# Edge softmax of a graph-attention layer: one shift for all edges, weights applied to the gathered rows by ScalarE

## The chip, the cores and the metric

The kernel runs on one core of a Trainium2 chip, in one launch. The metric is the device time of the whole program in microseconds (us). The kernel before takes 3746.93 us (median of three runs, 3745.76 to 3752.08).

Five engines run side by side, each through its own instruction list in order, and wait for one another by semaphores: PE (TensorE, matrix products into PSUM), DVE (VectorE), ACT (ScalarE), POOL (GpSimd, here the engine that issues the row gathers) and SP (SyncE, which issues plain DMA transfers).

## The reference, cut to what matters

A two-layer graph network over 6250 nodes of 256 features and 106250 edges sorted by target. Each layer adds three terms to its input: a graph convolution, a linear attention ("mix") and a mixture of 8 experts. The change concerns the graph convolution of the second layer, attention over the edges of each target node:

```
h = h_dir * h_mag                       # one 256-wide row per node
scores = h[src] @ a_s + h[tgt] @ a_t    # one number per edge
mx = maximum(segment_max(scores, tgt), -1e9)
ex = exp(scores - mx[tgt])
se = segment_sum(ex, tgt)
agg = segment_sum(h[src] * (ex / (se[tgt] + 1e-10)), tgt)
h_combined = h + agg                    # then mapped to the Poincare ball
```

The term `h[tgt] @ a_t` is the same for all edges of one target.

## The kernel before, in words

Nodes are cut into 50 tiles of 125 (`T`), edges of a tile into 18 chunks (`CH`) of 128 edges, one edge per partition. Two tiles (u = 0 and 1) make a pair; there are 25 pairs. Matrices are float32.

The program is a row of blocks. The ones that matter here: the first layer (several blocks, to 2055 us), a short block that forms the softmax over all nodes for the mix (from 2061 us), and the second layer's loop over pairs (from 2131 us to the end). Body j of that last loop runs the experts of pair j, and woven into it the work before the experts for pair j+1 ("front") and the edge work for pair j+2 ("ahead").

The edge work of one tile, in the kernel before:

- POOL, `gather_h` (L1537): copies the tile's 18 index columns (L1543), then issues 18 indirect DMAs (L1546) that bring 128 rows of 258 floats each into `ring[:, u]`: h (256), a one, and the source score `h @ a_s`. It may start once the products of the tile two before have read that half of `ring` (counter `c_agg`).
- DVE, `one_hot` (L2071): a matrix of zeros and ones in float16 that says which of the 125 targets each edge has.
- DVE, `maxima` (L2077): score plus bound (L2081), times the one-hot (L2086), maximum over the 18 chunks (L2090). It waits for the gathered rows.
- PE, `turn_max` (L1860): transposes that; DVE, `shift` (L2093): maximum per target, a few steps on it (L2100 to L2104), and a diagonal matrix (L2106); PE, `shift_row` (L1866): spreads the shift over all partitions.
- ACT, `edge_exp` (L1980): 18 exponentials of 128x125, one per chunk (L1985), with the source score as bias; DVE, `edge_weights` (L2108): times the one-hot (L2111).
- PE, `weighted_sums` (L1871): 18 products of 128x125 weights by 128x257 rows, summed in PSUM (L1876). A float32 product is two matmul records in the trace, so 36 for a tile.
- DVE, `combine` (L2114): divides by the sum of weights (column 256) and adds h.

On PE and ACT the order inside a body is written out by hand. PE: `hidden` of experts 0 and 1 (L1920), `turn_weights` and `expert_biases` (L1905, L1911), `weighted_sums(j+1, 1)`, then for e = 0 to 7 the output product of expert e (L1939) and `hidden(e+2)`; after e = 0 also `mixer` (L1885), after e = 3 `weighted_sums(j+2, 0)` and `turn_x3` (L264), after e = 4 `logits` (L1898). ACT: `copy_weights` (L2016), gelu of experts 0 to 2 (L2025, two instructions each), `edge_exp(j+2, 0)`, `tanh` (L1990), gelu 3 to 5, `normalize_x3` (L1996) and `copy_x3` (L2002), gelu 6 and 7, `router_exp` (L2006), `hand_on` (L2012), `edge_exp(j+2, 1)`. Exp and gelu stand in different function tables, and ACT loads a table (ACT_TABLE_LOAD) on each change.

A block of loops that computes the layer by sweeps over all edges (from L1678 on) is entered only if a flag is set.

Of the kernel before, what the change touches and what calls it, by code (L numbers as in the profile page):

```python
# [21 lines left out]
P = 128  # L22
N = 6250
E = 106250
D = 256
# [22 lines left out]
FAR = 9.0  # L48

# [25 lines left out]
def gps_kernel(nc, a, out):  # L75
    ctx = ExitStack()
    with ctx:
# [67 lines left out]
        flag = sb("flag", [1, 1], I32)  # L145
        ht_all = sb("ht_all", [T, NT])
        iota8 = sb("iota8", [T, EX])
        fl = sb("fl", [P, 4])
        lay = sb("lay", [P, 512])
# [849 lines left out]
        with nc.Block() as block:  # L999
            @block.sync  # L1000
            def _(sp):
# [19 lines left out]
                def store_h(p):  # L1021
                    wait(sp, made, 1)
                    wait(sp, b_h, 3 * (p + 1))
                    sp.dma_start(pair_rows(htab, p), hrow[:, :, :]).then_inc(b_hs, 16)
                    sp.dma_start(pair_rows(hbase_d, p), hrow[:, :, 0:D]).then_inc(b_hs, 16)
# [268 lines left out]
            def _(dve):  # L1294
# [97 lines left out]
                def squares(p):  # L1392
                    wait(dve, b_hr, p + 1)
                    wait(dve, b_h, 3 * p)
# [7 lines left out]
                def scaled_h(p):  # L1402
# [20 lines left out]
                    dve.tensor_tensor(hrow[:, :, D + 1], ext[:, :, 1], smp[:, 3, :], ALU.mult).then_inc(b_h, 1)  # L1423
                    dve.tensor_tensor(hrow[:, :, 0:D], tmpp[:, :, :], col(smp[:, 3, :], D), ALU.mult).then_inc(b_h, 1)
# [64 lines left out]
        c_hk = again(b_seg)  # L1489
        c_V = again(b_cnt)  # L1490
        c_vm = again(b_router)
        c_vT = again(b_mag)
        c_chain = again(b_hn)
        c_dg = again(b_hnTp)
        c_row = again(b_hnT)
# [40 lines left out]
        m_product = sem("m_product")  # L1536
        def gather_h(pool, i):  # L1537
# [12 lines left out]
        with nc.Block() as block:  # L1550
# [18 lines left out]
            def _(dve):  # L1569
                dve.memset(zeros[:, 0:P], 0.0).then_inc(m_copied, 1)  # L1570
                dve.memset(ctxs, 0.0).then_inc(m_copied, 1)
                dve.tensor_reduce(fl[:, 0:1], kT_all[:, :], AX, ALU.max).then_inc(m_max, 1)
# [3 lines left out]
                def body(i):  # L1576
                    for s in range(M_SLOTS):
                        n = M_SLOTS * i + s
                        wait(dve, m_t, n + 1)
                        wait(dve, m_ctx, M_SLOTS * (i - 1) + s + 1)  # L1580
                        dve.tensor_copy(ekT[:, s, :], ps[m_banks[s]][0:T, 0:2 * HID1]).then_inc(m_c, 1)
                body(0)
                with dve.Fori(1, PAIRS // M_SLOTS) as i:
                    body(i)
                dve.wait_ge(m_ctx, PAIRS)
# [28 lines left out]
            def _(pe):  # L1614
# [4 lines left out]
                          skip_group_check=True)  # L1619

# [201 lines left out]
        with nc.Block() as block:  # L1822
# [36 lines left out]
            def _(pe):  # L1859
                def turn_max(i, u):  # L1860
                    t = 2 * i + u
                    wait(pe, c_vm, t + 1)
                    wait(pe, c_E, CH * t)
                    pe.transpose(ps[3][0:T, 0:P], vm[:, u, :], ident[:, :]).then_inc(c_vT, 1)

                def shift_row(i, u):  # L1866

                    wait(pe, c_dg, 2 * i + u + 1)
                    pe.matmul(ps[3][:, P:P + T], ones[0:T, :], dg[:, u, :], start=True, stop=True).then_inc(c_row, 1)  # L1869
# [54 lines left out]
                def body(j, front, post, ahead):  # L1924
# [7 lines left out]
                    for e in range(EX):  # L1932
# [9 lines left out]
                        if e == 0 and ahead:  # L1942
                            turn_max(j + 2, 0)
# [4 lines left out]
                        if e == 0 and ahead:  # L1948
                            shift_row(j + 2, 0)
# [6 lines left out]
                        if e == 4 and ahead:  # L1956
                            turn_max(j + 2, 1)
                        if e == 5 and ahead:
                            shift_row(j + 2, 1)

                turn_max(0, 0)
                shift_row(0, 0)
                turn_max(0, 1)
                weighted_sums(0, 0)
                shift_row(0, 1)
                weighted_sums(0, 1)
                mixer(0)
                turn_x3(0)
                turn_max(1, 0)
                shift_row(1, 0)  # L1970
                logits(0)
                weighted_sums(1, 0)
                turn_max(1, 1)
                shift_row(1, 1)
# [85 lines left out]
            def _(dve):  # L2060
# [16 lines left out]
                def maxima(i, u):  # L2077

                    t = i * 2 + u
                    wait(dve, c_rows[u], 16 * CH * (i + 1))  # L2080
                    dve.tensor_scalar(hk[:, u, :], ring[:, u, :, D + 1], hbound[:, 0:1], None, ALU.add)\  # L2081
                        .then_inc(c_hk, 1)
                    wait(dve, c_hk, t + 1)
                    wait(dve, c_hot, t + 1)
                    wait(dve, c_agg, t - 1)
                    dve.tensor_tensor(big[:, u, :, :], hot[:, u, :, :], col(hk[:, u, :], T), ALU.mult)\  # L2086
                        .then_inc(c_V, 1)
                    wait(dve, c_V, t + 1)
                    wait(dve, c_vT, t - 1)
                    dve.tensor_reduce(vm[:, u, :], big[:, u, :, :].rearrange("p c d -> p d c"), AX, ALU.max)\  # L2090
                        .then_inc(c_vm, 1)

                def shift(i, u):  # L2093

                    t = i * 2 + u
                    step = steps(c_chain, 4 * t)
                    ht = ht_all[:, bass.ds(t, 1)]
                    m, s = sm[:, 0, u:u + 1], sm[:, 1, u:u + 1]
                    wait(dve, c_vT, t + 1)
                    step(dve.tensor_reduce(m, ps[3][0:T, 0:P], AX, ALU.max))  # L2100
                    step(dve.tensor_scalar(s, m, nbound[0:T, 0:1], ht, ALU.add, ALU.add))
                    step(dve.tensor_scalar(s, s, -1e9, ht, ALU.max, ALU.subtract))

                    step(dve.scalar_tensor_tensor(s, m, 0.0, s, ALU.is_gt, ALU.mult))  # L2104
                    wait(dve, c_row, t - 1)
                    dve.tensor_scalar(dg[:, u, :], ident[0:T, 0:T], s, -1.0, ALU.mult, ALU.mult).then_inc(c_dg, 1)  # L2106

                def edge_weights(i, u):  # L2108
                    t = i * 2 + u
                    wait(dve, c_E, CH * (t + 1))  # L2110
                    dve.scalar_tensor_tensor(big[:, u, :, :], big[:, u, :, :], FAR, hot[:, u, :, :],  # L2111
                                             ALU.min, ALU.mult).then_inc(c_P, 1)

                def combine(i):  # L2114
# [121 lines left out]
                def body(j, front, post, ahead):  # L2236
                    keep_weights(j)
                    add_input(j)
                    if ahead:
                        one_hot(j + 2, 0)  # L2240
                        maxima(j + 2, 0)
# [3 lines left out]
                    if ahead:  # L2245
                        shift(j + 2, 0)
# [3 lines left out]
                    if ahead:  # L2250
                        edge_weights(j + 2, 0)
# [6 lines left out]
                    if ahead:  # L2258
                        one_hot(j + 2, 1)
                        maxima(j + 2, 1)  # L2260
# [59 lines left out]
```

## Time and profile before

| | us |
|---|---|
| median of three runs | 3746.93 |
| the profiled execution's span, first to last instruction | 3741.3 |
| median less that span (what lies around it) | 5.6 |
| busy in the span: PE / DVE / POOL / ACT | 3201.7 / 2413.8 / 2120.2 / 1274.6 |

The profile gives a page of totals, groups of instructions by program line, and the instructions of a stretch in order of time. Lines are those of the kernel before. A stage is read by following which wait ends last in it, and not by the engine with the largest total. TensorE's granted clock is given in tenths or as a share of full speed: 1.00 is 2.4 GHz, 0.50 is 1.2 GHz.

### The profile page before, as it was taken

To read this page: it belongs to the slowest core of one execution; us is meant where nothing else is said; L and a number is where in the kernel's file an instruction comes from. 1 tells how busy PE (TensorE), PEld (TensorE's weight loads), DVE (VectorE), ACT (ScalarE), POOL (GpSimd) and SP (SyncE) were. 2 spreads that over 40 slices of the span, in tenths; PEclk is the share of its full clock that TensorE was granted. 3 is DMA by queue.
4 is the path that set the end of the run, shared out by engine and by line. 5 is a ranking of instruction groups with operands and counts; after the bars stand their busy time and mean duration, and the time that the engine had idled before them with its cause. 6 is when DMAs were issued, how large, how long until landed. Compare 5 with 4: busy or idle time off the path is not lost. (4 is left out here: it accounts for less than half of the span.)

```text
span 3741.3 us, 53255 instructions
## 1 busy us (share of the span) xinstructions
PE 3201.7 (86%) x14540; PEld 2607.9 (70%) x14540; DVE 2413.8 (65%) x6254; ACT 1274.6 (34%) x3021; POOL 2120.2 (57%) x2093
## 2 busy tenths in 40 slices
PE   1888379999999999999997657888888888888888
PEld 1444258888888888888886646777777777777777
DVE  2777446565656565656553456787878787878784
ACT  0455023333333333333332123343333333333332
POOL 0222476666666565656530367777777777676760
PEclk7999689999999999999999578999999898989899
DMA  4222333333333333333320323333333333333330
GB/s 141 69 69 71 110 113 102 109 102 107 106 104 108 103 109 100 110 100 111 99 69 25 110 73 101 85 98 90 97 91 97 90 98 91 97 90 95 90 95 9
DMA packets 221505, 349.71 MB, mean 93 GB/s; under 512 B 61646, under 2 KB 163480, under 8 KB 221461
## 3 DMA queue, kind: packets, MB, share of 16 engines
q0 software_dynamic: 86400, 236.97, 22.4%
q1 hardware_dynamic: 135061, 112.22, 10.1%
q8 instruction: 20, 0.33, 0.0%
q14 instruction: 24, 0.20, 0.0%
HBM read 297.80 MB, written 51.25 MB: 93 GB/s over the span
## 5 line engine op out<-in xcount | busy, mean ns | idle before, releaser
L1546 POOL DMA_INDIRECT ring<-htab,idx x900 | 1009.0, 1121 | 267.6 <-issue 267.1
L721 POOL DMA_INDIRECT ring<-xtab,idx x900 | 948.4, 1054 | 270.7 <-issue 270.2
L1250 ACT ACTIVATE h<-ps,bn 128x250 f32<-128x250 f32 x800 | 401.8, 557 | 933.4 <-PE ps L1055 748.9
L1876 PE MATMUL ps<-ring,kT_all 128*125 128x257 f32 x1800 | 437.8, 405 | 48.4 <-DVE kT_all L2111 48.4
L1876 PEld LDWEIGHTS ps<-ring,kT_all 128*125 128x125 f32 x1800 | 360.5, 202 | 121.0 <-DVE kT_all L2111 58.6
L2025 ACT ACTIVATE h<-ps,cols 128x250 f32<-128x250 f32 x400 | 160.7, 468 | 775.4 <-PE ps L1920 774.8
L1939 PE MATMUL ps<-W,h 128*125 128x256 f32 x1600 | 415.7, 409 | 6.1 <-ACT h L2025 6.1
L1920 PE MATMUL ps<-uT,W 128*128 128x250 f32 x1600 | 397.8, 397 | 0.0
L1055 PE MATMUL ps<-h,W 128*128 128x250 f32 x1600 | 372.6, 375 | 18.4 <-ACT h L1250 18.4
L1183 PE MATMUL ps<-Wo,h 128*125 128x256 f32 x1600 | 380.4, 381 | 3.8 <-ACT h L1250 1.2
L1055 PE MATMUL ps<-uT,W 128*128 128x250 f32 x1600 | 379.1, 379 | 1.8 <-ACT h L1250 1.8
L1920 PEld LDWEIGHTS ps<-uT,W 128*128 128x128 f32 x1600 | 327.6, 206 | 46.0
L1939 PEld LDWEIGHTS ps<-W,h 128*125 128x125 f32 x1600 | 315.0, 203 | 63.0 <-ACT h L2025 15.5
L1055 PEld LDWEIGHTS ps<-h,W 128*128 128x128 f32 x1600 | 301.5, 190 | 58.7 <-issue 25.0
L1183 PEld LDWEIGHTS ps<-Wo,h 128*125 128x125 f32 x1600 | 298.0, 187 | 55.6 <-ACT h L1250 13.9
L1055 PEld LDWEIGHTS ps<-uT,W 128*128 128x128 f32 x1600 | 295.2, 191 | 37.3 <-ACT h L1250 2.5
L1378 DVE SCALAR_TENSOR_TENSOR acc<-ps,wE,acc 125x256 f32<-125x256 f32 x300 | 131.1, 478 | 243.0 <-PE ps L1183 242.4
L1543 POOL COPY idx<-srcw 128x18 int32 (+1 forms) x50 | 61.8, 1236 | 370.9 <-PE ps L1876 221.8
L1985 ACT ACTIVATE kT_all<-ps,ring 128x125 f32<-128x125 f32 x900 | 235.6, 420 | 87.0 <-PE ps L1869 87.0
L1068 PE MATMUL ps<-ring,hot 128*125 128x512 f16 x900 | 209.5, 388 | 48.2 <-DVE hots L1305 34.8
L2090 DVE TENSOR_REDUCE lay<-kT_all 128x125 f32<-128x2250 f32 x50 | 217.0, 4340 | 1.7
L1305 DVE TENSOR_REDUCE hots<-hot 128x125 f16<-128x2250 f16 x50 | 216.3, 4327 | 1.7
(308 smaller groups left out, 4172.7 us busy)
## 6 DMA issues: line engine op xcount, KB each, us to landing
ring<-xtab,idx POOLq DMA_INDIRECT x900, 2.8
ring<-htab,idx POOLq DMA_INDIRECT x900
htab<-hrow SPq DMA_DIRECT2D x25, 252.0 KB
nslow_d<-zeros SPq DMA_DIRECT2D x25, 250.0 KB
xin<-in_x SPq DMA_DIRECT2D x50, 125.0 KB
xtab<-ring SPq DMA_DIRECT2D x50, 125.0 KB
xnT_d<-xT SPq DMA_DIRECT2D x50, 125.0 KB, 3.6
base<-nslow_d SPq DMA_DIRECT2D x25, 250.0 KB
```

What stands on the lines that cost most here:

```text
L721: pool.indirect_dma_start(ring16[:, u, c, 0:2 * D], None, xtab, bass.IndirectOffsetOnAxis(ap=idx[:, u, c:c + 1], axis=0)).then_inc(b_rows[ ...
L1055: last = pe.matmul(ps[bank][:, m * D:m * D + TP], w[:, e, k, m * P:m * P + P], rhs[:, k, :], start=(k == 0), stop=(k == KD - 1))
L1068: pe.matmul(ps[u][0:T, :], hot[:, u, c, :], ring16[:, u, c, 0:2 * D], start=(c == 0), stop=(c == CH - 1))
L1183: last = pe.matmul(ps[4 + e % 2][0:T, u * D:u * D + D], h2[:, k, u * T:u * T + T], Wo[:, e, k, :], start=(k == 0), stop=(k == KD - 1))
L1250: act.activation(target[:, m, :], ps[bank][:, m * D:m * D + TP], ACT.Relu, bias=bn[:, layer, 1, 2 * e + m:2 * e + m + 1], scale=bn[:, laye ...
L1305: dve.tensor_reduce(hots[:, u, :], hot[:, u, :, :].rearrange("p c d -> p d c"), AX, ALU.add)\
L1546: pool.indirect_dma_start(ring[:, u, c, :], None, htab, bass.IndirectOffsetOnAxis(ap=idx[:, u, c:c + 1], axis=0)).then_inc(c_rows[u], 16)
L1876: last = pe.matmul(ps[u][0:T, 0:D + 1], big[:, u, c, :], ring[:, u, c, 0:D + 1], start=(c == 0), stop=(c == CH - 1))
L1920: last = pe.matmul(ps[bank][:, m * D:m * D + TP], W1[:, e, k, m * P:m * P + P], uT[:, k, :], start=(k == 0), stop=(k == KD - 1))
L1939: last = pe.matmul(ps[4 + e % 2][0:T, u * D:u * D + D], src[:, k, u * T:u * T + T], W2[:, e, k, :], start=(k == 0), stop=(k == KD - 1))
L1985: act.activation(big[:, u, c, :], ps[3][:, P:P + T], ACT.Exp, bias=ring[:, u, c, D + 1:D + 2]).then_inc(c_E, 1)
L2090: dve.tensor_reduce(vm[:, u, :], big[:, u, :, :].rearrange("p c d -> p d c"), AX, ALU.max)\
```

## The change

The per-target maximum is replaced by one number for all edges: the maximum of all source scores. Since the target's part of the score cancels in the quotient, only the source score is left: the weight of an edge is exp(source score - maximum + 40). ACT computes 18 weights per partition in one instruction and multiplies the gathered rows (and their column of ones) by them in place, with 18 copies of 128x257 that have the weight as scale. The one-hot, now float32, is written by DVE straight into the array that PE reads, and is PE's weight matrix as it stands.

- Gone per tile: `maxima`, `shift`, `edge_weights` on DVE, `turn_max` and `shift_row` on PE, 18 exponentials on ACT.
- New per tile: one exponential of 128x18 and 18 scaled copies on ACT. `edge_exp` now waits for the gathered rows (before, `maxima` did), and `weighted_sums` for both the one-hot and the copies.
- The first layer keeps the source scores in a second array (`hs_all`, one more small DVE instruction per pair). The block between the layers finds the maximum of the scores, and three ends that decide whether the float range suffices: if source scores spread over more than 104, the flag is set and the sweeps run.
- At the loop's start PE runs `mixer(0)` ahead of the first weighted sums.

```diff
-                def turn_max(i, u): ...
-                def shift_row(i, u): ...
                 def weighted_sums(i, u):
                     t = 2 * i + u
+                    wait(pe, c_hot, t + 1)
                     wait(pe, c_P, t + 1)
                     wait(pe, c_hc, t - 1)
...
                 def edge_exp(i, u):
                     t = 2 * i + u
-                    wait(act, c_row, t + 1)
-                    wait(act, c_vm, t + 1)
+                    wait(act, c_rows[u], 16 * CH * (i + 1))
+                    act.activation(hk[:, u, :], ring[:, u, :, D + 1], ACT.Exp, bias=gx[:, 3:4]).then_inc(c_E, 1)
+                    wait(act, c_E, t + 1)
                     for c in range(CH):
-                        act.activation(big[:, u, c, :], ps[3][:, P:P + T], ACT.Exp,
-                                       bias=ring[:, u, c, D + 1:D + 2]).then_inc(c_E, 1)
+                        last = act.activation(ring[:, u, c, 0:D + 1], ring[:, u, c, 0:D + 1], ACT.Copy,
+                                              scale=hk[:, u, c:c + 1])
+                    last.then_inc(c_P, 1)
...
                 def one_hot(i, u):
                     t = i * 2 + u
-                    wait(dve, c_P, t - 1)
-                    dve.tensor_tensor(hot[:, u, :, :], col(relw[:, bass.ds(t * CH, CH)], T),
+                    wait(dve, c_agg, t - 1)
+                    dve.tensor_tensor(big[:, u, :, :], col(relw[:, bass.ds(t * CH, CH)], T),
                                       mid(iota[:, :], CH), ALU.is_equal).then_inc(c_hot, 1)
-                def maxima(i, u): ...
-                def shift(i, u): ...
-                def edge_weights(i, u): ...
...
-                        dve.tensor_scalar(sm[:, 5, u:u + 1], ps[u][0:T, D:D + 1], 1e-10, None, ALU.add).then_inc(c_se, 1)
+                        dve.tensor_scalar(sm[:, 5, u:u + 1], ps[u][0:T, D:D + 1], 1e-37, None, ALU.max).then_inc(c_se, 1)
...
+                e_step(dve.tensor_reduce(ends[:, 0:1], hs_all[:, :], AX, ALU.max))
...
+                e_step(dve.tensor_scalar(gx[:, 3:4], gx[:, 0:1], -1.0, LIFT, ALU.mult, ALU.add))
+                e_step(dve.tensor_tensor(gx[:, 4:5], gx[:, 0:1], gx[:, 1:2], ALU.add))
+                e_step(dve.tensor_scalar(gx[:, 4:5], gx[:, 4:5], SPREAD, None, ALU.is_gt))
...
+                e_step(dve.tensor_copy(flag[:, :], gx[0:1, 6:7]))
```

On ACT, from the copy of the expert weights (`wT`) of a body to the transposed-back input (`uTf`), the order of the kernel before is:

```order
L2016 COPY wT<-ps 8x250
L2025 ACT_TABLE_LOAD
L2025 ACTIVATE h<-ps,cols 128x250 x6
L1985 ACT_TABLE_LOAD
L1985 ACTIVATE kT_all<-ps,ring 128x125 x18
L1990 ACTIVATE sm<-sm 125x2
L2025 ACT_TABLE_LOAD
L2025 ACTIVATE h<-ps,cols 128x250 x6
L1996 ACTIVATE xn<-v_all,nb,rs 125x256 x2
```

The changed kernel has in the same place:

```order
L2030 COPY wT<-ps 8x250
L2039 ACT_TABLE_LOAD
L2039 ACTIVATE h<-ps,cols 128x250 x6
L1995 ACT_TABLE_LOAD
L1995 ACTIVATE hk<-ring,gx 128x18
L1998 ACTIVATE ring<-ring,hk 128x257 x18
L2004 ACTIVATE sm<-sm 125x2
L2039 ACT_TABLE_LOAD
L2039 ACTIVATE h<-ps,cols 128x250 x6
L2010 ACTIVATE xn<-v_all,nb,rs 125x256 x2
```

The place between gelu 2 and `tanh` is the same; the 18 exponentials have become one small exponential and 18 copies of twice the width.

On PE, from the weighted sums of tile u = 1 to the second expert's output product, the order before is (L1864 is `turn_max`, L1869 `shift_row`):

```order
L1911 MATMUL ps<-b,wT 125x256 x2
L1876 MATMUL ps<-ring,kT_all 125x257 x18
L1939 MATMUL ps<-W,h 125x256 x4
L1864 MATMUL ps<-ident,lay 125x128
L1920 MATMUL ps<-uT,W 128x250 x4
L1885 MATMUL ps<-M,xT 125x256 x4
L1869 MATMUL ps<-lay,ones 128x125
```

and in the changed kernel:

```order
L1939 MATMUL ps<-b,wT 125x256 x2
L1904 MATMUL ps<-ring,kT_all 125x257 x18
L1967 MATMUL ps<-W,h 125x256 x4
L1948 MATMUL ps<-uT,W 128x250 x4
L1913 MATMUL ps<-M,xT 125x256 x4
```

The two small matmuls that stood between the expert products, and for which PE waited on DVE, are gone; nothing else moved.

## Rows read from the trace of the kernel before

**Rows 1.** The page's part 1: busy us, share of span, instructions.
```profile
PE 3201.7 (86%) x14540; PEld 2607.9 (70%) x14540; DVE 2413.8 (65%) x6254; ACT 1274.6 (34%) x3021; POOL 2120.2 (57%) x2093
```

**Rows 2.** POOL and DVE in time: start, duration, instruction, [idle before <- releaser].
```profile
2721.39 2.25 POOL L1543 COPY idx<-srcw 128x18 int32 x1 [2.99 <-PE ps L1876]
2752.28 0.24 DVE L2081 TENSOR_SCALAR hk<-ring,hbound 128x18 f32<-128x18 f32 x1 [2.62 <-DMA ring<-htab,idx]
2754.59 0.52 POOL L1543 COPY idx<-srcw 128x18 int32 x1 [4.11 <-PE ps L1876]
```

**Rows 3.** PE in time, one period of the second layer's loop.
```profile
2742.58 1.12 PE L1911 MATMUL ps<-b,wT 8*125 8x256 f32 x4 [0.45 <-ACT wT L2016]
2744.96 9.46 PE L1876 MATMUL ps<-ring,kT_all 128*125 128x257 f32 x36 [1.26 <-DVE kT_all L2111]
2754.26 1.89 PE L1939 MATMUL ps<-W,h 128*125 128x256 f32 x8
2759.56 0.37 PE L1864 MATMUL ps<-ident,lay 128*125 128x128 f32 x1 [3.41 <-DVE lay L2090]
2771.04 1.99 PE L1939 MATMUL ps<-W,h 128*125 128x256 f32 x8 [0.20 <-ACT h L2025]
2774.56 7.98 PE L1876 MATMUL ps<-ring,kT_all 128*125 128x257 f32 x36
2789.49 0.57 PE L1864 MATMUL ps<-ident,lay 128*125 128x128 f32 x1 [2.33 <-DVE lay L2090]
2789.86 3.62 PE L1939 MATMUL ps<-W,h 128*125 128x256 f32 x8
```

**Rows 4.** ACT in time, the same period.
```profile
2734.90 0.83 ACT L2025 ACTIVATE h<-ps,cols 128x250 f32<-128x250 f32 x2 [9.04 <-PE ps L1920]
2742.17 0.36 ACT L2016 COPY wT<-ps 8x250 f32<-8x250 f32 x1
2761.68 0.83 ACT L2025 ACTIVATE h<-ps,cols 128x250 f32<-128x250 f32 x2 [16.29 <-PE ps L1920]
2764.04 4.72 ACT L1985 ACTIVATE kT_all<-ps,ring 128x125 f32<-128x125 f32 x18 [0.22 <-PE ps L1869]
2770.16 1.55 ACT L2025 ACTIVATE h<-ps,cols 128x250 f32<-128x250 f32 x4
2779.08 1.09 ACT L1996 ACTIVATE xn<-v_all,nb,rs 125x256 f32<-125x256 f32 x2 [3.49 <-DVE nb L289]
2796.31 0.83 ACT L2025 ACTIVATE h<-ps,cols 128x250 f32<-128x250 f32 x2 [9.05 <-PE ps L1920]
```

**Rows 5.** Groups by line: count | busy us, mean ns | idle before <- releaser.
```profile
L1985 ACT ACTIVATE kT_all<-ps,ring 128x125 f32<-128x125 f32 x900 | 235.6, 420 | 87.0 <-PE ps L1869 87.0
L1996 ACT ACTIVATE xn<-v_all,nb,rs 125x256 f32<-125x256 f32 x50 | 27.3, 592 | 87.8 <-DVE nb L289 87.8
L2090 DVE TENSOR_REDUCE lay<-kT_all 128x125 f32<-128x2250 f32 x50 | 217.0, 4340 | 1.7
L2086 DVE TENSOR_TENSOR kT_all<-hot,hk 128x2250 f32<-128x2250 f16 x50 | 125.1, 2503 | 2.0 <-DVE hk L2081 0.3
L2111 DVE SCALAR_TENSOR_TENSOR kT_all<-kT_all,hot 128x2250 f32<-128x2250 f32 x50 | 125.1, 2502 | 45.8 <-ACT kT_all L1985 45.8
```

**Rows 6.** ACT in time in the block between the layers, SBUF to SBUF.
```profile
2068.37 3.26 ACT L1607 ACTIVATE Wo<-kT_all,fl 128x250 f32<-128x250 f32 x8 [21.48 <-DVE fl L1574]
```

**Rows 7.** PE in windows of 2 us: length, busy (count), granted clock, DMA share, GB/s.
```profile
2727.40:2729.40 2.00, 1.29 (x4) 0.50 0.32 101
2757.40:2759.40 2.00, 0.00 (x0) 1.00 0.35 109
```

**Rows 8.** DVE and PE in time: start of the loop's block, first and last of 23 sums.
```profile
2131.85 2.50 DVE L2074 TENSOR_TENSOR hot<-relw,iota 128x2250 f16<-128x2250 f32 x1 [1.77 <-PEq L1678]
2239.25 8.08 PE L1876 MATMUL ps<-ring,kT_all 128*125 128x257 f32 x36 [0.49 <-DVE kT_all L2111]
3605.09 9.48 PE L1876 MATMUL ps<-ring,kT_all 128*125 128x257 f32 x36 [1.26 <-DVE kT_all L2111]
```

More of the change, by code:

```diff
@@ L48 @@
 FAR = 9.0
+LIFT = 40.0
+SPREAD = 104.0
 def col(ap, n):
@@ L145, in gps_kernel @@
         flag = sb("flag", [1, 1], I32)
+        lay = sb("lay", [P, 512])
         ht_all = sb("ht_all", [T, NT])
+        hs_all = sb("hs_all", [T, NT])
+        opp = lay[0:T, 0:NT]
+        ends = lay[0:T, 64:67]
+        end3 = lay[0:3, 68:72]
+        gx = sb("gx", [P, 8])
         iota8 = sb("iota8", [T, EX])
         fl = sb("fl", [P, 4])
-        lay = sb("lay", [P, 512])
         nothing = sb("nothing", [1, 96])
@@ L1022, in store_h @@
                     wait(sp, made, 1)
-                    wait(sp, b_h, 3 * (p + 1))
+                    wait(sp, b_h, 4 * (p + 1))
                     sp.dma_start(pair_rows(htab, p), hrow[:, :, :]).then_inc(b_hs, 16)
@@ L1393, in squares @@
                     wait(dve, b_hr, p + 1)
-                    wait(dve, b_h, 3 * p)
+                    wait(dve, b_h, 4 * p)
                     dve.tensor_tensor(tmpp[:, :, :], bank2(6), mid(gb[:, :], 2), ALU.add).then_inc(b_hb, 1)
@@ L1571, in _, with e_step @@
                 dve.memset(ctxs, 0.0).then_inc(m_copied, 1)
+                e = [0]
+                def e_step(ins):
+                    e[0] += 1
+                    ins.then_inc(m_ends, 1)
+                    dve.wait_ge(m_ends, e[0])
+                e_step(dve.tensor_reduce(ends[:, 0:1], hs_all[:, :], AX, ALU.max))
+                e_step(dve.tensor_scalar(opp[:, :], hs_all[:, :], -1.0, None, ALU.mult))
+                e_step(dve.tensor_reduce(ends[:, 1:2], opp[:, :], AX, ALU.max))
+                e_step(dve.tensor_scalar(opp[:, :], ht_all[:, :], -1.0, None, ALU.mult))
+                e_step(dve.tensor_reduce(ends[:, 2:3], opp[:, :], AX, ALU.max))
                 dve.tensor_reduce(fl[:, 0:1], kT_all[:, :], AX, ALU.max).then_inc(m_max, 1)
@@ L1619, in _ @@
                           skip_group_check=True)
+                pe.wait_ge(m_ends, 5)
+                pe.transpose(ps[7][0:3, 0:T], ends[:, :], ident[0:T, 0:T]).then_inc(m_turned, 1)
+                pe.wait_ge(m_ends, 7)
+                pe.matmul(ps[7][:, P:P + 3], ones[0:3, :], end3[:, 0:3], start=True, stop=True).then_inc(m_turned, 1)
                 def turn(n, s):
@@ L1955, in body @@
                             logits(j + 1)
[L1956 to L1963, printed above, removed]
+                mixer(0)
                 weighted_sums(0, 0)
-                shift_row(0, 1)
                 weighted_sums(0, 1)
-                mixer(0)
                 turn_x3(0)
-                turn_max(1, 0)
-                shift_row(1, 0)
                 logits(0)
                 weighted_sums(1, 0)
-                turn_max(1, 1)
-                shift_row(1, 1)
                 pe.wait_ge(load_experts1, 64)
@@ L2072, in one_hot @@
                     t = i * 2 + u
-                    wait(dve, c_P, t - 1)
-                    dve.tensor_tensor(hot[:, u, :, :], col(relw[:, bass.ds(t * CH, CH)], T),
+                    wait(dve, c_agg, t - 1)
+                    dve.tensor_tensor(big[:, u, :, :], col(relw[:, bass.ds(t * CH, CH)], T),
                                       mid(iota[:, :], CH), ALU.is_equal).then_inc(c_hot, 1)
[L2077 to L2112, printed above, removed]
                 def combine(i):
@@ L2259, in body @@
                         one_hot(j + 2, 1)
-                        maxima(j + 2, 1)
                     add_expert(j, 4)
-                    if ahead:
-                        shift(j + 2, 1)
                     if front:
@@ L2269, in body @@
                     add_expert(j, 6)
-                    if ahead:
-                        edge_weights(j + 2, 1)
                     add_expert(j, 7)
                 one_hot(0, 0)
-                maxima(0, 0)
-                shift(0, 0)
                 one_hot(0, 1)
-                maxima(0, 1)
-                edge_weights(0, 0)
-                shift(0, 1)
-                edge_weights(0, 1)
                 one_hot(1, 0)
@@ L2284, in _ @@
                     stage(0)
-                maxima(1, 0)
-                shift(1, 0)
                 one_hot(1, 1)
@@ L2289, in _ @@
                 shares(0)
-                edge_weights(1, 0)
-                maxima(1, 1)
-                shift(1, 1)
-                edge_weights(1, 1)
                 pipeline(dve, body)
```

40 lines of the change are left out of this document (16 added, 24 removed).

## The prediction

> **What bounds the kernel now.** I read the page's totals first. PE leads with 86% of the span [rows 1], but a busy share says nothing of which wait ends last, so I went on to the chain of waits for the stage that the change touches, the second layer's loop. There the chain runs in a circle through all engines, and the rows in time show it. After the sums of tile u = 0, POOL copies indices at 2721.39 and gathers; the rows have landed at 2752.28, and DVE has idled 2.62 us for them [rows 2]. DVE forms the per-target maxima, and PE waits 3.41 us for them before `turn_max` [rows 3]. Then come the shift, the 18 exponentials from 2764.04, tanh, a table load, gelu 3 at 2770.16 [rows 4], the output product of expert 3 at 2771.04, and the next sums of u = 0 at 2774.56, which end at 2782.5 [rows 3] and release POOL. One turn is the period: gelu 7 to gelu 7, 2734.90 to 2796.31, 61.4 us [rows 4]. No engine is full in it. POOL waits 2.99 and 4.11 us for PE [rows 2], so its work with everything that holds it up is 61.4 - 7.1 = 54.3 us. PE waits 0.45, 1.26, 3.41 and 2.33 us and runs part of its products slowly: eight records of L1939 take 3.62 us after the last wait instead of 1.89, and the sums of u = 1 take 9.46 instead of 7.98 [rows 3].
>
> **What leaves.** DVE loses 4.34 + 2.50 + 2.50 us per tile [rows 5], 18.7 us of a period. That gives nothing by itself, since DVE isn't full; what counts is that these stand in the circle. PE's waits for the maxima go (3.41 and 2.33 us), so does the wait for the one-hot product (1.26). The one-hot itself stays (2.50 us), depends on no gather, and is written long before its sums.
>
> **What comes.** ACT's 18 exponentials of 125 columns cost (4.72 - 0.42)/17 = 0.253 us each from start to start [rows 4, 5], 4.55 us in all. The 18 copies have 257 columns, read SBUF and write SBUF, with one operand per partition (the scale). No row shows just that. From below: gelu of 250 columns from PSUM, four in 1.55 and two in 0.83, so 0.36 each [rows 4]. From above: L1996, SBUF to SBUF, 256 columns with two such operands, two in 1.09 with a single one at 0.592, so 0.50 each [rows 4, 5]; and 0.592 if copies didn't overlap at all. Nearest is L1607, SBUF to SBUF, 250 columns, one operand: eight in 3.26, 0.41 each with the first one's latency in it [rows 6]. I take 0.40, so 7.2 us a tile, and 0.35 us for the small exponential and the wait for its result (between 0.25, an exponential of 125 columns start to start, and 0.59, the full length of L1996; the upper end would add 0.5 to a period).
>
> The Trainium skill ("ScalarE: Activation LUTs", What ACT_TABLE_LOAD costs) prices such an instruction at 186 ns and 0.833 ns a column, 93 ns more for each pointer operand, less 93 ns where instructions follow one another. By that a copy would be an estimated 0.400 us and the sum below the same; L1607 agrees.
>
> **The new circle.** With the maxima gone, PE and ACT form a circle of their own, since ACT holds gelu 3 and the copy of the expert weights behind the copies of the rows. I walk through it from gelu 7 with the row's times, replacing 4.55 by 0.35 + 7.2:
> - gelu 7 to the copy of the expert weights: 2742.17 - 2734.90 = 7.27 [rows 4], now 10.3.
> - from there to the sums of u = 1: 0.41 to the bias products at 2742.58, then 2744.96 - 1.26 - 2742.58 = 1.12 [rows 3]: 1.5.
> - the sums 7.8, the output product 1.9, hidden 2 at the same length: gelu 2 starts 11.5 after the sums start. Before it took 2761.68 - 2744.96 = 16.7 [rows 3, 4]; the difference is the 3.41 wait and the slow clock.
> - gelu 2 to gelu 3: 2770.16 - 2761.68 = 8.48, less 0.22 waited and 4.55, plus 7.55: 11.3.
> - gelu 3 to its product: 0.9 [rows 3, 4].
> - that product to gelu 7: up to the logits' end 2789.49 - 2.33 - 2771.04 = 16.1 [rows 3], then one output product and one hidden at full clock, 3.7: 19.8.
>
> Together 55.3 us, or 40.9 + 36 times the copy's cost. The gather's circle is shorter: rows land 30.9 us after POOL's copy [rows 2], then 7.55, 1.5 for tanh and the table, 0.9, 3.5 and 8.0 us make 52.4. So gathers arrive some 3 us before ACT asks for them, and POOL at 54.3 or less still just fits. The wait for gathered rows on ACT has gelu 3 and, at the body's end, the weights' copy queued behind it; with that slack neither is held by a gather. DVE's tanh chain ends before the sums of u = 0 do, so `turn_x3` isn't late.
>
> **The clock.** In this circle PE idles twice: about 3.5 us before the bias products (0.45 now, and the weights' copy comes 3.0 later), and at least 3.0 us before expert 3's product (0.20 now, and gelu 3 comes 2.8 later). What idling does to the clock the rows show both ways: in the 2.33 us wait it stood at 0.50, which is 1.2 GHz, while in the 3.41 us wait it stayed at 1.00, 2.4 GHz [rows 7]. The price of one slow stretch is 9.46 - 7.98 = 1.5 us on the sums [rows 3], and on expert products 2.8: from 2789.86 to gelu 7 at 2796.31 it takes 6.45 where 3.7 would do [rows 3, 4]. Both idle places now lie in the circle, so it pays in full. I take 1.5 for the first and half of 2.8 for the second: period 55.3 + 2.9 = 58.2.
>
> **Ahead of the loop and after it.** The block starts at 2131.85 and the 23 sums of u = 1 in bodies 0 to 22 start from 2239.25 to 3605.09 [rows 8]. The first copies can start at once, as their rows are there: 2131.85 + 7.55 = 2139.4. Sums of 9.5 (slow clock) to 2149; then two gathers behind one another, the second 26 us after the first, landing 30.9 after its own start, at 2206; plus 7.55 of copies and 1.5: 2215, say 2214, for the first of the 23. From the last of them one more period and then the unchanged tail: 3741.3 - 3605.09 - 61.4 = 74.8. The block between the layers gets five small DVE steps ahead of the maximum over keys, some 5 x 0.24 = 1.2 us and a wait, 1.5; its twelve later steps lie beside PE's sums there. The one more small DVE step per pair in the first layer lies beside the gathers there; uncovered, at the 0.24 us of L2081 [rows 2], it would be 25 x 0.24 = 6 us. The span becomes 2214 + 23 x 58.2 + 74.8 + 1.5 = 3629. Around the span lie 5.6 us in the median, so 3634.5; I say 3635.
>
> **Rivals.**
> - The clock stays up, or falls only once briefly: period 55.3 to 56.5, time 2214 + 23 x 55.3 + 74.8 + 1.5 + 5.6 = 3568, to 3595. POOL's 54.3 is the floor there, 3545. For it: the 3.41 us wait that left the clock alone. Against: two idle stretches of that length in every period.
> - The clock falls fully at both places: 55.3 + 1.5 + 2.8 = 59.6, 3667. For it: the 2.33 us wait that was enough. The Trainium skill ("TensorE: Matmul & The Clock Gate", Part 1) says that the slow state is the default and that activity lifts it; by that both stretches pay, and the time would be this one. The trace agrees at one wait and not at the other.
> - Slower: ACT's copies don't overlap, say because each reads and writes the same row in place, and cost 0.592 each, L1996's full length [rows 5]. Then the circle is 40.9 + 21.3 + 2.9 = 65.1 and the time 3793. It turns slower than before at a period of 63.1, a copy of 0.53 with the clock as forecast. For it: no in-place scaled copy stands in the trace. Against: L1996 and the exponentials overlap.
> - Same: a copy near 0.53 by chance.
> - The change doesn't do what it says: the flag is set and the sweeps run, 2500 of them, each with a maximum over 17 chunks on DVE; at L2090's 4.34 us [rows 5] these alone are over 10 ms. The source scores of the reference's inputs run from -33.2 to 31.4, a spread of 64.6 against a limit of 104. Under 1%.
>
> **Chances.** Forecast (period 56.5 to 59) 0.45; clock up 0.22; clock down twice, or copies of 0.42 to 0.50 (to 3720), 0.22; slower 0.07; same 0.03; the rest 0.01. A difference under 0.2%, 7.5 us, is what a measurement of this kernel can't tell from none. So faster 0.89, same 0.03, slower 0.08. The range of 3550 to 3710 reaches from POOL's floor to a copy of 0.48 with the clock as forecast.
>
> **What would show it.** In the loop: L1998 x18 in about 7.3 us; a period of 57 to 59; POOL waiting on the sums' counter, not ACT on gathers; PE's idle moved to just before the bias products (waiting for the weights' copy) and before expert 3's product (waiting for gelu 3), 3 to 4 us each, with clock 0.50 behind one or both; the first of the 23 sums near 2214. Wrong would be: `hk` exponentials that wait for the gather DMA (then the gather's circle binds), a copy over 0.45, or DVE in the chain.

## Result and the profile after

The changed kernel takes 3708.62 us (median of four runs, 3707.53 to 3713.69) against 3746.35 for the kernel before in the same runs: a ratio of 0.9902 (0.9886 to 0.9917). It is faster by 1.0%, 38 us. 3635 us were forecast, 111 us less than before. The direction and the range hold, the size does not: two thirds of the expected gain did not come. Ratios here and below are times over the time of the kernel before in the same runs, with a 95% interval in brackets.

The profiled execution has a span of 3705.7 us, 35.6 less than before. The first view is the page's totals after (busy us, share of the span, instructions), to be held against [rows 1]:

```profile
PE 3211.2 (87%) x14393; PEld 2619.0 (71%) x14393; DVE 1895.3 (51%) x5848; ACT 1419.5 (38%) x3071; POOL 2003.4 (54%) x2093
```

DVE lost 518 us of work and POOL 117; ACT gained 145. PE issues fewer products than before (14393 records against 14540) and is busy 9.5 us longer. So some of its products have become slower, and the loop shows where. Next is PE in one period of the loop (start, length, line, tiles, shapes, count; in brackets the idle time before and who ended it), the counterpart of [rows 3]:

```profile
2704.71 2.04 PE L1939 MATMUL ps<-b,wT 8*125 8x256 f32 x4 [3.71 <-ACT wT L2030]
2706.68 10.49 PE L1904 MATMUL ps<-ring,kT_all 128*125 128x257 f32 x36
2717.01 1.89 PE L1967 MATMUL ps<-W,h 128*125 128x256 f32 x8
...
2732.72 3.78 PE L1967 MATMUL ps<-W,h 128*125 128x256 f32 x8 [3.57 <-ACT h L2039]
2736.29 3.15 PE L1948 MATMUL ps<-uT,W 128*128 128x250 f32 x8
2739.27 7.98 PE L1904 MATMUL ps<-ring,kT_all 128*125 128x257 f32 x36
```

The three waits for DVE are gone. Two others stand in their place, both for ACT, at the two places that the prediction named: 3.71 us before the bias products and 3.57 us before expert 3's product. Behind each, the first products take nearly twice their time: the bias products 2.04 us where 1.12 stood in [rows 3], expert 3's product 3.78 where 1.99 stood. The sums of u = 1 are slow for a part: 10.49 us against 7.98 for those of u = 0.

The granted clock says why. These are windows of 2 us on PE (length, PE busy with its count, granted clock, DMA share, GB/s):

```profile
2701.99:2703.99 2.00, 0.00 (x0) 1.00 0.47 113
2703.99:2705.99 2.00, 1.28 (x3) 0.70 0.55 145
2705.99:2707.99 2.00, 2.00 (x5) 0.50 0.64 200
2707.99:2709.99 2.00, 2.00 (x6) 0.50 0.26 66
...
2711.99:2713.99 2.00, 2.00 (x11) 1.00 0.23 69
...
2729.99:2731.99 2.00, 0.00 (x0) 1.00 0.42 118
2731.99:2733.99 2.00, 1.27 (x3) 0.52 0.39 95
...
2735.99:2737.99 2.00, 2.00 (x7) 0.50 0.50 126
...
2739.99:2741.99 2.00, 2.00 (x11) 1.00 0.17 54
```

For most of the idle stretch the clock still reads 1.00, 2.4 GHz. It falls to 0.50, 1.2 GHz, about when the work comes back, and that work then runs at half speed before the clock rises again. In [rows 7] one idle stretch of a period brought the clock down and a longer one did not; here both do, and in all of the loop's periods: expert 3's product reads 3.78 us in 23 of 23 of them, and the sums of u = 1 take 10.4 to 10.8.

ACT in the same period, against [rows 4]:

```profile
2693.99 0.83 ACT L2039 ACTIVATE h<-ps,cols 128x250 f32<-128x250 f32 x2 [3.46 <-PE ps L1948]
...
2697.11 7.30 ACT L1998 ACTIVATE ring<-ring,hk 128x257 f32<-128x257 f32 x18
2704.32 0.34 ACT L2030 COPY wT<-ps 8x250 f32<-8x250 f32 x1
...
2720.63 0.83 ACT L2039 ACTIVATE h<-ps,cols 128x250 f32<-128x250 f32 x2 [13.11 <-PE ps L1948]
...
2723.13 7.30 ACT L1998 ACTIVATE ring<-ring,hk 128x257 f32<-128x257 f32 x18
...
2731.83 1.55 ACT L2039 ACTIVATE h<-ps,cols 128x250 f32<-128x250 f32 x4
...
2755.43 0.83 ACT L2039 ACTIVATE h<-ps,cols 128x250 f32<-128x250 f32 x2 [3.46 <-PE ps L1948]
```

Gelu 7 to gelu 7 is 2755.43 - 2693.99 = 61.44 us (the mean over the loop, below, is 61.47). Before it was 61.4 [rows 4]. **In the steady loop the change brought nothing.** The gather's circle no longer sets the pace; POOL's index copies wait longer for the sums than in [rows 2]:

```profile
2717.34 0.20 POOL L1547 COPY idx<-srcw 128x18 int32 x1 [6.57 <-PE ps L1904]
...
2747.51 0.20 POOL L1547 COPY idx<-srcw 128x18 int32 x1 [4.95 <-PE ps L1904]
```

The 35.6 us come from the ends of the loop. First and last of the 23 sums of u = 1, against [rows 8]:

```profile
2214.47 10.84 PE L1904 MATMUL ps<-ring,kT_all 128*125 128x257 f32 x36
...
3566.81 10.50 PE L1904 MATMUL ps<-ring,kT_all 128*125 128x257 f32 x36
```

The first starts 2239.25 - 2214.47 = 24.8 us earlier: no sweep for maxima stands ahead of the first sums. From the first to the last there are 22 periods, 1365.84 us before and 1352.34 after, 13.5 less. After, that is 61.47 a period. The steady period is equal, so the 13.5 us are the loop's first turns, which were longer before (the first 70.2 us, then 64.2 and 64.1, from sums to sums). Behind the last the kernel takes 138.9 us against 136.2. Together -24.8 - 13.5 + 2.7 = -35.6.

### The profile page after: what moved, and what is told of

It reads as the page before. It is cut to its first block and busy times, and to the rows that moved or that the text cites. A ratio compares the mean times of both kernels' runs of the same rounds, so it can differ in the third digit from the quotient of the medians.

```text
span 3705.7 us, 52071 instructions
## 1 busy us (share of the span) xinstructions
PE 3211.2 (87%) x14393; PEld 2619.0 (71%) x14393; DVE 1895.3 (51%) x5848; ACT 1419.5 (38%) x3071; POOL 2003.4 (54%) x2093
## 3 DMA queue, kind: packets, MB, share of 16 engines
q1 hardware_dynamic: 135061, 112.22, 10.4%
## 5 line engine op out<-in xcount | busy, mean ns | idle before, releaser
L1550 POOL DMA_INDIRECT ring<-htab,idx x900 | 943.3, 1048 | 274.6 <-issue 274.3
L1904 PE MATMUL ps<-ring,kT_all 128*125 128x257 f32 x1800 | 462.1, 421 | 13.1 <-issue 13.1
L1904 PEld LDWEIGHTS ps<-ring,kT_all 128*125 128x125 f32 x1800 | 377.8, 212 | 99.1 <-issue 28.8
L1998 ACT ACTIVATE ring<-ring,hk 128x257 f32<-128x257 f32 x900 | 365.1, 496 | 1.6
L2210 DVE SCALAR_TENSOR_TENSOR acc<-ps,wE,acc 125x256 f32<-125x256 f32 x300 | 131.3, 479 | 264.3 <-PE ps L1967 257.1
L1385 DVE SCALAR_TENSOR_TENSOR acc<-ps,wE,acc 125x256 f32<-125x256 f32 x300 | 131.1, 479 | 240.8 <-PE ps L1190 240.4
L1547 POOL COPY idx<-srcw 128x18 int32 (+1 forms) x50 | 12.0, 241 | 443.4 <-PE ps L1904 294.8
```

What stands on the lines that cost most here:

```text
L1550: pool.indirect_dma_start(ring[:, u, c, :], None, htab, bass.IndirectOffsetOnAxis(ap=idx[:, u, c:c + 1], axis=0)).then_inc(c_rows[u], 16)
L1904: last = pe.matmul(ps[u][0:T, 0:D + 1], big[:, u, c, :], ring[:, u, c, 0:D + 1], start=(c == 0), stop=(c == CH - 1))
L1998: last = act.activation(ring[:, u, c, 0:D + 1], ring[:, u, c, 0:D + 1], ACT.Copy, scale=hk[:, u, c:c + 1])
```

## The experiments

Two theories were to be told apart. **Clock:** the new circle of PE and ACT is 55.3 us as predicted, and two falls of the clock, one behind each idle place, add the 6 us that make it 61.4. **Waits:** the circle is longer than worked out, or something else paces the loop, and the slow products only fill time that would be idle. If the clock is the cause, constant products in PE's idle places, which compute nothing that is used and go to an unused bank, must make the kernel faster. The runs of the kernel before beside the experiments stood at 3742.8 to 3744.8 us; ratios are against those.

### Both idle places filled

```diff
+                def fill(n):
+                    for _ in range(n):
+                        pe.matmul(ps[3][:, 0:512], W1[:, 0, 0, 0:P], f2[:, 0:512], start=True, stop=True)
...
                     turn_weights(j)
+                    if front:
+                        fill(4)
                     expert_biases(j)
...
                         src = h1 if e % 2 == 0 else h2
+                        if e == 3 and ahead:
+                            fill(4)
                         wait(pe, c_g, 2 * n + 2)
```

> The changed kernel (3709 us) with eight products of constant weights into an unused PSUM bank added to each body: four in PE's idle time before the bias products, four before expert 3's product (3.4 us each at full clock). Theory (the clock that falls in these two idle places costs 3.4 and 2.9 us of a 61.5 us period): the granted clock stays at 1.00 there, the period falls to 55 to 56 and the time by 23 x 6 = 140 us, to about 3565. Rival (the slow stretch is not from idling but from what ACT and PE do to the same rows, or PE is simply full): the clock still falls, and the time stays at 3709 or rises by some 20.

3566.34 us, ratio 0.9531 (0.9515 to 0.9546). PE around the two places:

```profile
2653.51 3.60 PE L1945 MATMUL ps<-W 128*128 128x512 f32 x8
2657.38 1.12 PE L1939 MATMUL ps<-b,wT 8*125 8x256 f32 x4 [0.27 <-ACT wT L2038]
2658.44 8.08 PE L1904 MATMUL ps<-ring,kT_all 128*125 128x257 f32 x36
2666.36 1.89 PE L1975 MATMUL ps<-W,h 128*125 128x256 f32 x8
...
2678.34 3.59 PE L1945 MATMUL ps<-W 128*128 128x512 f32 x8
2682.07 1.99 PE L1975 MATMUL ps<-W,h 128*125 128x256 f32 x8
...
2685.59 7.98 PE L1904 MATMUL ps<-ring,kT_all 128*125 128x257 f32 x36
```

L1945 is the constant product. Behind it everything has its full-clock length, and the period is 55.1 us, sums to sums. From 2400 to 3400 us the granted clock is 1.00 on the mean, against 0.89 in the changed kernel without these products. Some 140 us (the ratio falls from 0.9902 to 0.9531) come from products that nothing uses: the slow clock was the whole of the missing gain and more, and the circle worked out from rows of before (55.3) is right to 0.2 us. It also gives the price of each place from lengths alone. From the bias products to expert 0's product, behind the sums, it took 2717.01 - 2704.71 = 12.30 us, now 2666.36 - 2657.38 = 8.98: 3.3 us. From expert 3's product to the sums of u = 0 it took 2739.27 - 2732.72 = 6.55, now 2685.59 - 2682.07 = 3.52: 3.0 us.

### One place at a time

Of the edit above, the first run keeps only the lines ahead of the bias products, the second only those ahead of expert 3's product:

```diff
                     turn_weights(j)
+                    if front:
+                        fill(4)
                     expert_biases(j)
```

```diff
                         src = h1 if e % 2 == 0 else h2
+                        if e == 3 and ahead:
+                            fill(4)
                         wait(pe, c_g, 2 * n + 2)
```

> Only the four products before the bias products. Theory: 23 x 3.4 = 78 us less than 3709, about 3631, and the second place keeps its slow stretch. Rival: 3709 or more. A third way: the two places are coupled, and the clock falls longer at the second when it doesn't at the first; then the gain is smaller than 78.

> Only the four products before expert 3's product. Theory: 23 x 2.9 = 67 us less than 3709, about 3642. Rival: 3709 or more. If the two places add, the gains of the two single kernels sum to that of both.

The first alone: 3631.43 us, 0.9702 (0.9686 to 0.9718). The second alone: 3634.95, 0.9710 (0.9694 to 0.9726). The unfilled place keeps its wait (3.58 and 3.71 us) and its slow products. One fill takes 2.0 and 1.9 points off the ratio of 0.9902, both together 3.7: the two falls cost nearly the same and, within the intervals, add up.

### Half filled

At both places two products stand instead of four:

```diff
-                        fill(4)
+                        fill(2)
```

> As the kernel with both fills (3566 us), but two products instead of four at each place, so that PE still idles about 2.0 and 1.9 us instead of 3.7 and 3.6 (before) or 0.3 and 0.2 (both filled). If a stretch of 2 us already brings the clock down as the 2.33 us wait of the kernel before did: 3690 to 3709, the whole loss stays. If the loss shrinks with the idle time: near 3640. If only the longer idle counts: near 3566.

3586.95 us, 0.9579 (0.9557 to 0.9601), which lies at none of the three expected values. About 2 us of idle time remain at each place, and most of the loss is gone. The trace has the same wait with different outcomes; these are two periods of it:

```profile
2665.41 1.96 PE L1939 MATMUL ps<-b,wT 8*125 8x256 f32 x4 [1.99 <-ACT wT L2038]
2667.30 10.57 PE L1904 MATMUL ps<-ring,kT_all 128*125 128x257 f32 x36
...
2778.90 1.12 PE L1939 MATMUL ps<-b,wT 8*125 8x256 f32 x4 [1.99 <-ACT wT L2038]
2779.95 8.08 PE L1904 MATMUL ps<-ring,kT_all 128*125 128x257 f32 x36
```

Of the 23 sums of u = 1 behind the loop's first, 13 take 8.08 us, six 9.76 and four 10.5 to 10.6. Expert 3's product reads 1.99 in all periods, behind a wait of 1.86. Priced by the excess, 6 x 1.7 and 4 x 3.3 (the bias products with them), the falls that are left make 23 us over the filled kernel; measured are 21. So the cost of a single wait doesn't shrink in proportion to its length: equal waits bring a whole fall, a partial one (9.76 us) or none.

### The kernel before, its waits filled

```diff
                     if front:
+                        fill(2)
                         weighted_sums(j + 1, 1)
...
                         if e == 0 and ahead:
+                            fill(7)
                             turn_max(j + 2, 0)
...
                         if e == 4 and ahead:
+                            fill(5)
                             turn_max(j + 2, 1)
```

The products have 256 columns here.

> The kernel before, with constant products (128x256, into an unused part of a PSUM bank) in its three PE waits: seven before the first transpose of maxima, five before the second, two before the sums of u = 1. Theory: in the kernel before the slow stretches lie beside the gather of u = 0 and not in its circle (gather, maxima, exponentials, expert 3's product, sums of u = 0), so the clock rises and the time stays: 3743 within 10. Rival: the slow stretches counted in the kernel before as well; then up to 23 x 4.3 = 99 us less.

3768.87 us, 1.0063 (1.0042 to 1.0084): slower by 0.6%, which neither theory had. The sums of u = 1 do get faster, 8.08 instead of 9.47 in most periods, and nothing is gained by it, as it must be if these slow products lay outside the gather's circle. But the wait of u = 0 before `turn_max` lies on that circle, and 2.6 to 4.4 us of it remain behind the seven products, since PE now comes there earlier:

```profile
2762.54 0.37 PE L1864 MATMUL ps<-ident,lay 128*125 128x128 f32 x1 [2.60 <-DVE lay L2097]
2762.74 3.34 PE L1924 MATMUL ps<-uT,W 128*128 128x250 f32 x8
```

Hidden 2 (L1924) takes 3.34 us where before it takes 1.88 behind a wait of 3.41, and gelu 2 with the exponentials is queued behind it:

```profile
2759.77 1.88 PE L1920 MATMUL ps<-uT,W 128*128 128x250 f32 x8
```

In every period of this run it takes 3.1 to 3.5. From one index copy to the one two behind, the period rises from 61.4 to 62.6 us on the mean. The fills themselves hold nothing up: in both kernels `turn_max` starts some 0.1 us after its maxima are ready. So the fills moved the fall from a place that costs nothing to one that pays.

### Half of the copies on DVE

If ACT's 7.3 us of copies are what makes PE idle, then fewer of them should close both places in another way. Nine of the 18 chunks go to DVE, which has time. Not shown are the calls of `half` and PE's wait for it.

```diff
-                    for c in range(CH):
+                    for c in range(9):
                         last = act.activation(ring[:, u, c, 0:D + 1], ring[:, u, c, 0:D + 1], ACT.Copy, ...
...
+                def half(i, u):
+                    t = i * 2 + u
+                    wait(dve, c_E, t + 1)
+                    rows = ring[:, u, 9:CH, 0:D + 1]
+                    dve.tensor_tensor(rows, rows, col(hk[:, u, 9:CH], D + 1), ALU.mult).then_inc(c_half, 1)
```

> ACT scales only 9 of the 18 chunks; DVE, which has time, scales the other 9 with one multiplication of 128x2313 (about 2.5 us by the one-hot's rows). Theory (the circle holds 36 copies on ACT, and PE idles behind them): ACT's part shrinks by 3.6 us at both places, so idle time there falls from 3.7 and 3.6 us to near zero and the clock has no cause to fall: period 50 to 54 (PE's own work or POOL's floor binds next), time 3709 - 23 x (8 to 11) = 3455 to 3525. Rival (the clock or the circle isn't set by the copies): the time stays within 30 us of 3709; or DVE's two-input multiplication holds up POOL's gathers and the gain stays under 100.

3514.3 us, 0.9383 (0.9368 to 0.9399). The wait before the bias products shrinks to 0.45 us. Before expert 3's product some 2 us remain (40.1 us in 19 waits from 2400 to 3400 us), as ACT now waits for gathered rows (40.8 us in 19 waits). POOL has no idle time but its issue gaps, so it is the bound. And its gathers are slower beside DVE. DVE, then POOL, in the same stretch:

```profile
2649.27 2.57 DVE L2097 TENSOR_TENSOR ring<-ring,hk 128x2313 f32<-128x2313 f32 x1
2654.88 2.50 DVE L2090 TENSOR_TENSOR kT_all<-relw,iota 128x2250 f32<-128x2250 f32 x1
```

```profile
2649.96 2.71 POOL L1551 DMA_INDIRECT ring<-htab,idx  x1 [0.30 <-issue]
2652.97 0.95 POOL L1551 DMA_INDIRECT ring<-htab,idx  x1 [0.30 <-issue]
...
2655.47 2.72 POOL L1551 DMA_INDIRECT ring<-htab,idx  x1 [0.30 <-issue]
```

The gather that begins inside a long DVE instruction with two tensor inputs lasts until 0.8 us after that instruction's end, 2.7 us instead of 0.95. The length alone isn't the reason: in the kernel before, a reduction with one tensor input lasts longer still, and the gathers inside it stay at 0.95 to 0.99 us:

```profile
2755.09 4.33 DVE L2090 TENSOR_REDUCE lay<-kT_all 128x125 f32<-128x2250 f32 x1
```

```profile
2756.83 0.95 POOL L1546 DMA_INDIRECT ring<-htab,idx  x1 [0.30 <-issue]
```

The next run takes one such two-input instruction out of each tile and the one after it the other, by forms with one tensor and a number per partition (of the diff, the first of the two runs has the upper part alone):

```diff
-                    dve.tensor_tensor(rows, rows, col(hk[:, u, 9:CH], D + 1), ALU.mult).then_inc(c_half, 1)
+                    for c in range(9, CH):
+                        last = dve.tensor_scalar(ring[:, u, c, 0:D + 1], ring[:, u, c, 0:D + 1], hk[:, u, c:c + 1],
+                                                 None, ALU.mult)
+                    last.then_inc(c_half, 1)
...
-                    dve.tensor_tensor(big[:, u, :, :], col(relw[:, bass.ds(t * CH, CH)], T),
-                                      mid(iota[:, :], CH), ALU.is_equal).then_inc(c_hot, 1)
+                    for c in range(CH):
+                        last = dve.tensor_scalar(big[:, u, c, :], iota[:, :], relw[:, bass.ds(t * CH + c, 1)],
+                                                 None, ALU.is_equal)
+                    last.then_inc(c_hot, 1)
```

> As the kernel with half of the chunks scaled by DVE (3514 us; there POOL is never idle, and four gathers of a period take 2.7 to 2.9 instead of 0.95 us, each beside a DVE instruction with two tensor inputs), but DVE scales the nine chunks with nine instructions that have one tensor input and a scalar per partition. If only two tensor inputs hold up POOL: the two slow gathers at these places go, period 51.7 to about 49 to 50.5 with PE next, 3480 to 3500. If the scalar form holds POOL up too, or nine starts cost DVE more than it has: 3514 or more.

> As the one before, and the one-hot too by 18 instructions with one tensor input (about 3.5 us of DVE instead of 2.5). If two-input forms hold up POOL, no gather is slow any more and PE's own work binds (50 us): 3470 to 3495. If not: equal to the one before or slower by the longer DVE chain.

The copies alone in scalar form: 3452.67 us, 0.9215 (0.9196 to 0.9235), 62 us less than with the two-input form and better than expected. With the one-hot too: 3446.28, 0.9202 (0.9182 to 0.9222), below the expected range; but from the run before it only the median differs, the intervals overlap. In the first of them DVE's nine copies

```profile
2666.82 2.87 DVE L2097 TENSOR_SCALAR ring<-ring,hk 128x257 f32<-128x257 f32 x9
```

stand beside gathers of ordinary length:

```profile
2667.11 0.95 POOL L1551 DMA_INDIRECT ring<-htab,idx  x1 [0.30 <-issue]
2668.36 0.95 POOL L1551 DMA_INDIRECT ring<-htab,idx  x1 [0.30 <-issue]
```

and the groups of the gathers from 2400 to 3400 us in the three kernels (line, operation, count; busy us, mean ns; idle) put a number on it:

```profile
L1551 POOL DMA_INDIRECT ring<-htab,idx x681 | 780.0, 1145 | 201.8 <-issue 201.5 <-PE ps L1906 0.3
```

```profile
L1551 POOL DMA_INDIRECT ring<-htab,idx x686 | 717.4, 1046 | 205.8 <-issue 205.8
```

```profile
L1551 POOL DMA_INDIRECT ring<-htab,idx x680 | 651.7, 958 | 208.1 <-issue 208.1
```

1145, 1046 and 958 ns a gather: each two-input instruction that goes takes 0.09 to 0.10 us off the mean. In the last kernel POOL waits for sums again (72 us in these 1000), so it isn't the bound any more, which would explain why the second step is worth little.

### The fastest version

In that last kernel PE is left with waits of 0.45 and 0.76 us before the bias products and the sums, identical in all periods, and the products behind them are still slow in most: of 23 sums of u = 1 in the loop, 16 take 9.7 us and seven 8.05. Two of them:

```profile
2662.64 9.74 PE L1906 MATMUL ps<-ring,kT_all 128*125 128x257 f32 x36 [0.76 <-DVE ring L2099]
```

```profile
2713.34 8.05 PE L1906 MATMUL ps<-ring,kT_all 128*125 128x257 f32 x36 [0.76 <-DVE ring L2099]
```

One constant product of 256 columns goes ahead of the bias products and one of 384 ahead of the sums (the number is that of the columns here):

```diff
+                    if front:
+                        fill(256)
                     expert_biases(j)
                     if front:
+                        fill(384)
                         weighted_sums(j + 1, 1)
```

> The kernel with half the copies and the one-hot on DVE in scalar form (3446), with one constant product of 128x256 ahead of the expert biases and one of 128x384 ahead of the sums of u = 1, written to an unused PSUM bank: PE's two waits of 0.45 and 0.76 us there are filled, and nothing else is changed. In the trace without these products the sums of u = 1 take 9.74 us in about two periods of three and 8.05 in the others. Theory (a slow stretch on the circle costs what it adds to the products in it, and filled waits keep the clock up): sums at 8.05 to 8.1 in all periods, 16 x 1.7 = 27 us saved, 3410 to 3425, ratio about 0.912. Rival (POOL's 18 gathers of two tiles are the bound by now, and PE's slow stretch is hidden beside them): 3440 to 3450, and POOL's wait for the sums shrinks to nothing. Second rival (the products only delay the sums): 3455 or more.

3418.10 us (3416.55 to 3421.22), 0.9133 (0.9120 to 0.9145): the fastest of all, 8.7% under the kernel before, and 28 us under the version without the two products, where 16 x 1.7 = 27 were expected. Behind the loop's first, the sums of u = 1 now all read as this one (the last 7.98):

```profile
2654.91 8.05 PE L1906 MATMUL ps<-ring,kT_all 128*125 128x257 f32 x36
```

From 2400 to 3400 us PE, with the constant products, is busy 996 of 1000 us at a clock of 1.00, so in this version PE's own work is the bound.

## Why the prediction was wrong in size

**Right.** The chain moved from the gather's circle to one of PE and ACT. 18 copies take 7.30 us (7.2 forecast), PE idles 3.71 and 3.57 us at the two places named (3.5 and at least 3.0 forecast), POOL waits on sums and not ACT on gathers. The segments from gelu 7 to the weights' copy (10.33 against 10.3), gelu 2 to gelu 3 (11.2 against 11.3) and gelu 3 to its product (0.9) agree, and the run with both places filled shows the whole circle: 55.1 against 55.3.

**In part luck.** The first of the 23 sums starts at 2214.47, as forecast (2214), but two errors cancel on the way: POOL's copy for the second gather comes at 2179.70 and not at 2175, and the rows have landed for ACT 24.8 us behind it, at 2204.51, and not 30.9.

**The step that failed** is the part on the clock: "I take 1.5 for the first and half of 2.8 for the second". It measured 3.3 and 3.0. The period is 61.47 instead of 58.2, and 23 x 3.27 = 75 us is, but for 1.5, all of the difference between the 3629 of the sum and the span of 3705.7. The segments that were too short are just those behind the two places: weights' copy to sums 2.36 (1.5 forecast), sums to gelu 2 13.95 (11.5), product to gelu 7 22.71 (19.8).

Two errors make it up. The fall's *chance* at the second place was put at one half, on the strength of a 3.41 us wait that left the clock at 1.00 [rows 7]. That wait recurs in every steady period of before, and 20 times out of 20 hidden 2 behind it takes 1.88 us; behind the 2.33 us wait the product takes 3.62 in all of these periods. What looked like two draws was one pattern, repeated with the loop, and was no measure of a wait at another point of another loop. Why the longer wait spared the clock stays open. The price of 2.8 itself was near the 3.0 measured. And the fall's *price* at the first place was read from [rows 3], where the sums of u = 1 run only partly slow. A whole fall costs the bias products too, and about 3 us at either place; with that the rival "falls fully at both places" would have been 55.3 + 6.3 = 61.6, and its time 2214 + 23 x 61.6 + 74.8 + 1.5 + 5.6 = 3713, where 3708.6 was measured. The rival had the mechanism, and its 3667 the same wrong price.

The rule of the Trainium skill that was set beside this rival ("TensorE: Matmul & The Clock Gate", Part 1: the slow state is the default, activity lifts it) is borne out here at both places. The same part says that the monitor runs free of the program, so that the same work meets it at different points. The runs with half fills and with waits of 0.45 and 0.76 us fit that, since equal waits there end in 8.08 to 10.6 and in 8.05 or 9.74 us; but no run shows the monitor itself, and in the kernel before equal waits end alike in 20 periods.

The remaining terms are small. The tail is 2.7 us longer than before; 1.0 of it is its last sums of u = 1 (10.50 against 9.47), the rest wasn't followed up. The 1.5 us for the small steps ahead of the loop didn't show: its block starts at 2131.93 against 2131.85.

## What to carry to other kernels

When a change replaces waits that stood off the circle by waits on it, price the slow clock behind every idle place in full, bias products and all, and take it as the likelier case unless the trace shows that very place without it; one wait in the old loop that spared the clock is weak evidence for a new one. Where a few microseconds of PE idle time sit on the circle and can't be removed, constant products in that place are worth trying: they gave back some 140 us here. A fill that leaves a rest of the wait still won 122 of these us here, but the fills of the kernel before left a rest on its circle and lost 24: look first whether the slow products lie on the circle at all.

## What the runs showed of the hardware

- A whole fall of the clock cost 2.8 to 3.3 us of a period in the changed kernel (3.3 at the first place and 3.0 at the second by lengths; 3.0 and 2.8 by the times of the runs with one place filled against that with both), and a partial one 1.7. Equal waits met it or not: 1.99 us in 10 of 23 periods, 1.86 at the other place in none, 0.45 and 0.76 us together in 16 of 23, 3.57 to 3.71 us in all; in the kernel before 2.33 us in all of 20 periods and 3.41 us in none. What decides it between these isn't settled by the runs.
- A gather issued by POOL that starts inside a long DVE instruction (2.5 us) with two tensor inputs lasts until 0.8 us after that instruction ends: 2.7 us instead of 0.95. With the forms of one tensor and a number per partition it stays at 0.95, and 18 small one-hot instructions cost the kernel nothing though DVE is longer at them (3.6 us against 2.5). The Trainium skill ("SBUF — State Buffer", Who interferes with whom) says that a `tensor_tensor` with both inputs in SBUF contends with GpSimd's reads; these gathers, which read an index tile, agree. The same section infers that issuing a transfer is spared by it; here the gather's issue was held up, and the measurement decides.
- ACT's scaled copies in place overlap: 7.30/18 = 0.41 us each from start to start, where a single one lasts 0.496 us on the mean.
